# Low halves behind the second scan, another order at the attention's end, rows loaded behind weights, output in three parts

## The diff under test

VectorE takes the low halves of the attention rows (`split_n`) of tiles 1 to 3 of the batches with `prep` "w13" behind the second chunk's scan, not ahead of the first chunk. Around the end of batch 3 the matrix engine sums the statistics between the products of the last tile, VectorE alternates evictions with low halves, and ScalarE normalises the first tile ahead of `modulate2`; two chunks of the third tile are normalised ahead of another `modulate2`; the first feed-forward products wait for fewer evictions. The second tile of rows for the second layer norm has another place, in two parts, with another wait. In the feed-forward part the rows of the next step are loaded behind the first weight load, GpSimd's `combine_h` comes one step earlier, and the output of a step goes out as 1 MB and two times 0.5 MB, each behind its own additions.

```diff
@@ -107,7 +107,7 @@
         hop = place(0, [P, 7, 4, T], F16)
         w13_buf = [place(28 + 7 * i, [P, 2, 14, P], F16) for i in range(3)]
         xh = [place(49 + 8 * i, [P, TC, D]) for i in range(2)]
-        xp = [xa, place(24, [P, TC, D])]
+        xp = [(xa[:, 0:2], xa[:, 2:4]), (place(79, [P, 2, D]), place(174, [P, 2, D]))]
         h_sum = place(65, [P, 7, T])
         gate_b = place(79, [P, 2, T])
         hid_op = [place(kb, [P, 14, T], F16) for kb in (114, 128, 100, 86)]
@@ -185,6 +185,10 @@
         def parts(tile):
 
             return tile.rearrange("p (i l) t -> p l i t", l=2)
+
+        def chunk(tile, i):
+
+            return tile[i // 2][:, i % 2, :] if isinstance(tile, tuple) else tile[:, i, :]
 
         def ln2_source(st, kk, j):
 
@@ -425,9 +429,11 @@
                         if t == TPB - 2:
                             sp.wait_ge(t1_ready, KC * NT)
                         else:
-                            sp.wait_ge(r_ready, KC * (NT - 1))
+                            sp.wait_ge(h1_done, KC * NT)
                         i = t - (TPB - 2)
-                        sp.dma_start(xp[i].rearrange("p a b -> p (a b)"), x1_dram[i]).then_inc(xh_in[i], 16)
+                        for h in range(2):
+                            sp.dma_start(xp[i][h].rearrange("p a b -> p (a b)"), x1_dram[i][:, 2 * D * h:2 * D * (h + 1)]
+                                         ).then_inc(xh_in[i], 16)
                     if prep == "max":
                         if t < TPB - 1:
                             load_block(KC * t + 2)
@@ -503,7 +509,7 @@
 
             for st in range(NS):
                 if st > 0:
-                    sp.wait_ge(y_out[0], 16 * st)
+                    sp.wait_ge(y_out[0], 32 * st)
                     sp.wait_ge(y_out[1], 16 * st)
                 for i in range(2):
                     sp.dma_start(x1[i].rearrange("p a b -> p (a b)"), x1_dram[2 * st + i]).then_inc(x1_in[i], 16)
@@ -513,16 +519,16 @@
                     sp.dma_start(gate_b.rearrange("p h w -> p (h w)"),
                                  gate_b_dram[st // 2].rearrange("(one h) c t w -> one (h c t w)", one=1)
                                  .to_broadcast([P, 2 * T])).then_inc(gate_b_in, 16)
-                if st < NS - 1:
-                    sp.wait_ge(t2_ready, 2 * KC * (st + 1))
-                    for i in range(2):
-                        sp.dma_start(xh[i].rearrange("p a b -> p (a b)"), x1_dram[2 * st + 2 + i]
-                                     ).then_inc(xh_in[i], 16)
                 for half in range(2):
                     hb = 2 * st + half
                     for m in range(HALF):
                         if HALF * hb + m + 3 < NS * HC:
                             load_w13(HALF * hb + m + 3)
+                        if half == 0 and m == 0 and st < NS - 1:
+                            sp.wait_ge(t2_ready, 2 * KC * (st + 1))
+                            for i in range(2):
+                                sp.dma_start(xh[i].rearrange("p a b -> p (a b)"), x1_dram[2 * st + 2 + i]
+                                             ).then_inc(xh_in[i], 16)
                         if hb == 0 and m == 0:
                             store_w2(TPB - 1)
                         if hb == 0 and m == HALF // 2:
@@ -531,11 +537,14 @@
                                 load_w2(r)
                     for r in range(7 * hb + 4, min(7 * hb + 11, 14 * NS)):
                         load_w2(r)
-                sp.wait_ge(y_done, 16 * (st + 1))
-                for i in range(2):
-                    sp.dma_start(out_tiles[2 * st + i], x1[i]).then_inc(y_out[i], 16)
-            for i in range(2):
-                sp.wait_ge(y_out[i], 16 * NS)
+                sp.wait_ge(y_done, 16 * (st + 1) - 2)
+                sp.dma_start(out_tiles[2 * st + 1], x1[1]).then_inc(y_out[1], 16)
+                for tp in range(2):
+                    sp.wait_ge(y_done, 16 * (st + 1) - 1 + tp)
+                    sp.dma_start(out_tiles[2 * st][:, 2 * tp:2 * tp + 2], x1[0][:, 2 * tp:2 * tp + 2]
+                                 ).then_inc(y_out[0], 16)
+            sp.wait_ge(y_out[0], 32 * NS)
+            sp.wait_ge(y_out[1], 16 * NS)
 
 
         @block.gpsimd
@@ -729,7 +738,7 @@
                     hb = 2 * st + half
                     for it in range(2, HALF + 2):
                         hidden_sums(hb, it)
-                        if half == 1 and more and it == 6:
+                        if half == 1 and more and it == 5:
                             combine_h(st + 1, 0)
                     if half == 0 and more:
                         for u in range(2):
@@ -851,9 +860,9 @@
                 halves = stage_h.rearrange("p (i q l w) -> p l i q w", i=7, l=2, w=64)
                 copy(halves[:, 0, 3:7], stage_t.rearrange("p (i q w) -> p i q w", i=4, w=64)).then_inc(prep2_hi, 1)
 
-            def normalise_batch(b, t, n):
-
-                for c in range(KC):
+            def normalise_batch(b, t, n, chunks=range(KC)):
+
+                for c in chunks:
                     act.wait_ge(gn_done, b)
                     if c < KC - 1:
                         act.wait_ge(n_used, (KC - 1) * (n - 1) + c + 1)
@@ -875,14 +884,20 @@
                 for t in range(TPB):
                     n = b * TPB + t
                     if not qkv:
-                        normalise_batch(b, t, n)
+                        if t != 2:
+                            normalise_batch(b, t, n)
                         if t == 0:
+                            act.wait_ge(state_done, KC * NT)
+                            act.wait_ge(out_done, KC * NT)
+                            for j in range(KC):
+                                modulate2(0, 0, j, bank_gap[j])
                             high_h_blocks(0, 0)
                         if t == 1:
-                            act.wait_ge(t2_ready, 2 * KC)
                             high_h_sums(0, 0)
+                            normalise_batch(b, 2, n + 1, (0, 1))
                             for j in range(KC):
                                 modulate2(0, 1, j, j)
+                            normalise_batch(b, 2, n + 1, (2, 3))
                         if t == 2:
                             high_h_blocks(0, 1)
                         if t == TPB - 1:
@@ -920,11 +935,6 @@
                         if c == 2 and wo and t == 0:
 
                             normalise_batch(b, t, n)
-                    if last and t == TPB - 1:
-                        act.wait_ge(state_done, KC * NT)
-                        act.wait_ge(out_done, KC * NT)
-                        for j in range(KC):
-                            modulate2(0, 0, j, bank_gap[j])
                     if prep == "max" and t == 0:
                         copy_mod_rows((GA, SB, CB, GB))
                     if prep == "w13":
@@ -1065,7 +1075,7 @@
             def ln_statistics(tile, stat_sem, var_sem, n):
 
                 for c in range(TC):
-                    nc.vector.bn_stats(stats[:, 6 * c:6 * c + 6], tile[:, c, :]).then_inc(stat_sem, 1)
+                    nc.vector.bn_stats(stats[:, 6 * c:6 * c + 6], chunk(tile, c)).then_inc(stat_sem, 1)
                 dve.wait_ge(stat_sem, (TC + TC) * n + TC)
                 dve.sem_inc(passed, 1)
                 for c in range(TC):
@@ -1076,7 +1086,7 @@
 
             def normalise(dst, tile, done_sem):
                 for c in range(TC):
-                    nc.vector.tensor_scalar(dst[:, c, :], tile[:, c, :], mv[:, 2 * c:2 * c + 1], rstd[:, c:c + 1],
+                    nc.vector.tensor_scalar(chunk(dst, c), chunk(tile, c), mv[:, 2 * c:2 * c + 1], rstd[:, c:c + 1],
                                             ALU.subtract, ALU.mult).then_inc(done_sem, 1)
 
             def low_half(dst, src):
@@ -1262,9 +1272,9 @@
                         scalar=col(scale, S_W2), in1=stage_m[:, 4 * i:4 * i + 4, 0, :], op0=ALU.mult,
                         op1=ALU.subtract).then_inc(mid_lo, 1)
 
-            def split_n(n, t):
-
-                for c in range(KC):
+            def split_n(n, t, chunks=range(KC)):
+
+                for c in chunks:
                     if c < KC - 1:
                         dve.wait_ge(n_used, (KC - 1) * (n - 1) + c + 1)
                     else:
@@ -1274,7 +1284,7 @@
 
             def statistics2(st, u):
 
-                dve.wait_ge(xh_in[u], 16 * (st + 1))
+                dve.wait_ge(xh_in[u], 16 * (st + 2))
                 ln_statistics((xp if st == 0 else xh)[u], ln2_stat, ln2_var, 2 * st + u)
 
             def normalise2(st, u):
@@ -1308,7 +1318,7 @@
                         low_h(0, t // 2, (t % 2,))
                     if prep == "none" and t < TPB - 1:
                         split_n(n + 1, t + 1)
-                    if qkv and wo and t > 0:
+                    if prep == "w2" and t > 0:
                         split_n(n, t)
                     if prep == "max" and t == 0:
                         dve.wait_ge(ln_rstd, 2)
@@ -1340,6 +1350,8 @@
```

(29 more changed lines are left out.)

## The program it belongs to

```python
x = L0_attn_x                                       # (4, 2048, 512), float32
mod = (silu(c) @ wmod).reshape(4, 6, 1, -1)
sa, ca, ga, sb, cb, gb = (mod[:, i] for i in range(6))   # ga, gb kept at least 0.25 from zero
h = layernorm(x) * (1 + ca) + sa
r, k, v = sigmoid(h @ Wr.T), h @ Wk.T, h @ Wv.T
state = cumsum(k * v / clip(scale), axis=1) * scale      # scale = sigmoid(decay) ** position
out = r * state
normed = (out - mean) * rsqrt(var + eps) * gn_weight + gn_bias   # mean, var over a whole batch
x = x + ga * (normed @ Wo.T)
h = layernorm(x) * (1 + cb) + sb
hidden = fwht(silu(h @ W1.T) * (h @ W3.T))          # W1, W3: 2048 x 512
x = x + gb * (hidden @ W2.T)
```

## The kernel as it stood

| | |
|---|---|
| median of 3 runs | 2651.29 us (2648.02 to 2652.03) |
| the profiled execution | 2650.61 us, span 2648.8 us |
| PE busy | 2542.9 us, 96% of the span |
| DVE, ACT, POOL busy | 1798.3 us (68%), 1119.3 us (42%), 1012.9 us (38%) |
| moved by DMA | 348.68 MB, 132 GB/s in the mean |

### One profiled run, no edit

How to read it: one execution, slowest core, us unless ns; L and a number is a source line. 1 busy time by engine, 2 the same in 40 slices (tenths; PEclk the granted TensorE clock), 3 DMA queues, 4 the chain that set the end, 5 groups by cost and what they waited for, 6 DMA issues and landing times.

```text
span 2648.8 us, 37384 instructions
## 1 busy us (share of the span) xinstructions
PE 2542.9 (96%) x14480; PEld 1429.9 (54%) x14480; DVE 1798.3 (68%) x2216; ACT 1119.3 (42%) x1618; POOL 1012.9 (38%) x708
## 2 busy tenths in 40 slices
PE   6998998999988999999999999999999999999998
PEld 2344444444433566475665746556475664746656
DVE  7788787787755767566576666757566675766655
ACT  3234435436445535435343443533444353354432
POOL 0114464464446325233423523433343252334223
PEclk8999999999999999999999999999999999999999
DMA  7232334234545423432532343353243235224321
GB/s 269 101 143 88 112 109 166 92 127 151 183 141 231 163 98 110 181 100 105 192 116 88 123 170 102 101 192 110 91 166 125 98 110 189 98 98 162 116 89 62
DMA packets 102549, 348.68 MB, mean 132 GB/s; under 512 B 7140, under 2 KB 22884, under 8 KB 94568
## 3 DMA queue, kind: packets, MB, share of 16 engines
q1 hardware_dynamic: 102376, 346.29, 37.1%
HBM read 286.47 MB, written 59.79 MB: 131 GB/s over the span
## 4 chain that ended last, share of the span: by engine, by line
PE 69%; POOL 4%; DMA 3%; issue 2%; DVE 1%; ACT 1%; POOLq 0%; DVEq 0%; ACTq 0%
PE bank L1728 13%; PE bank L1732 12%; PE bank L1730 12%; PE bank L1804 7%; PE bank L1802 7%; PE bank L1805 7%; DMA arena<-w_scratch 3%; PE bank L1530 2%; PE bank L1528 2%; PE bank L1529 2%; PE bank L1536 1%; POOL arena L688 1%; PE bank L1691 1%; PE bank L1690 1%; PE bank L1689 1%
## 5 line engine op out<-in xcount | busy, mean ns | idle before, releaser
L1728 PE MATMUL bank<-arena 128*128 128x512 f16 x1792 | 680.7, 380 | 23.3 <-DMA arena<-w_scratch 12.3
L1730 PE MATMUL bank<-arena 128*128 128x512 f16 x1792 | 680.6, 380 | 0.0
L1732 PE MATMUL bank<-arena 128*128 128x512 f16 x1792 | 680.4, 380 | 0.0
L751 ACT ACTIVATE arena<-bank 128x512 f32<-128x512 f32 (+1 forms) x502 | 297.4, 597 | 893.8 <-PE bank L1732 719.5
L1802 PE MATMUL bank<-arena 128*128 128x256 f16 x1792 | 488.5, 273 | 0.0
L1805 PE MATMUL bank<-arena 128*128 128x256 f16 x1792 | 488.5, 273 | 0.0
L1804 PE MATMUL bank<-arena 128*128 128x256 f16 x1792 | 488.4, 273 | 0.0
L751 ACT ACTIVATE arena<-arena 128x512 f16<-128x512 f32 (+4 forms) x392 | 356.5, 950 | 151.3 <-POOL arena L722 59.2
L717 POOL TENSOR_TENSOR arena<-arena 128x512 f32<-128x512 f32 x64 | 95.2, 1487 | 653.3 <-DVE arena L1431 454.3
L1528 PE MATMUL bank<-arena 128*128 128x512 f16 x768 | 297.5, 387 | 43.6 <-DVE arena L1322 25.5
L1728 PEld LDWEIGHTS bank<-arena 128*128 128x128 f16 x1792 | 175.6, 98 | 232.5 <-DMA arena<-w_scratch 15.3
(11 more groups left out here) (155 smaller groups left out, 3683.5 us busy)
## 6 DMA issues: line engine op xcount, KB each, us to landing
arena<-w_scratch SPq DMA_DIRECT2D x128, 896.0 KB, 4.6
arena<-w_scratch SPq DMA_DIRECT2D x112, 512.0 KB, 3.3
arena<-x SPq DMA_DIRECT2D x32, 1024.0 KB, 5.4
arena<-x_scratch SPq DMA_DIRECT2D x32, 1024.0 KB, 8.4
x_scratch<-arena SPq DMA_DIRECT2D x16, 1024.0 KB, 3.9
out<-arena SPq DMA_DIRECT2D x16, 1024.0 KB, 5.5
w_scratch<-arena SPq DMA_DIRECT2D x8, 1792.0 KB, 7.0
arena<-w SPq DMA_DIRECT2D x8, 1024.0 KB, 8.1
```

What stands on the lines that cost most here:

```text
L751: return nc.scalar.activation(dst, src, ACT.Copy, scale=scale)
L1728: nc.tensor.matmul(psum[:, :], buf[:, kk, 2 * w, :], hop[:, h, 2 * kk, :], start=(first and kk == 0), stop=False, skip_group_check=True)
L1730: nc.tensor.matmul(psum[:, :], buf[:, kk, 2 * w, :], hop[:, h, 2 * kk + 1, :], start=False, stop=False, skip_group_check=True)
L1732: end = nc.tensor.matmul(psum[:, :], buf[:, kk, 2 * w + 1, :], hop[:, h, 2 * kk, :], start=False, stop=(last and kk == 1), skip_group_chec ...
```

## Forecast, written ahead of the run

The matrix engine, busy for 96% of the span, was taken as the bound, with gains only where it stands still. 21 + 6 + 15 + 9 + 4 = 55 us, less 5, gave 2601 us, between 2586 and 2622.

## Timing with the edit

Run time went down by 3.2%.

The kernel takes 2564.32 us (median of 4 runs, 2563.94 to 2566.56) against 2651.66 us before in the same comparison (4 runs, 2648.02 to 2652.68): a ratio of 0.9675, 95% interval 0.9658 to 0.9692. That is 87 us less.

A forecast was written before the change was run, and what follows sets the result against it.

The forecast's parts named there:

- low halves out of GpSimd's way: Projections' waits for VectorE's key-value product: about 21 us of 25.5 us gained, and some 6 us from slow matmuls after stalls.
- The attention's end: Waits of 8.9, 4.2 and 2.3 us at the end of the attention: 15 us gained, recovered matmul rate included.
- The feed-forward part: Six waits, 12.3 us in all, for weights queued behind 2 MB of rows: 9 us gained with weights first.
- the strongest way to a slower kernel: Scans meeting GpSimd's work, VectorE about 3 us late in 16 feed-forward halves and six tiles: about 2667 us; slower 0.03.
- The end: After the last addition, 10.1 us to the span's end: only the last 0.5 MB still has to leave, 4 us gained.
- The 5 us taken off for waits that reappear: Whole kernel: 5 us deducted from the summed gain of 55 us for waits expected to reappear elsewhere.

## Review

### Why the prediction was right in direction and too small

The forecast was 2601 us, 50 us less than before; the kernel took 2564 us, 87 us less. The matrix engine stood still less wherever that was expected, so the mechanisms held; three sizes were too small, one of them because a whole group of waits was passed over, and a deduction was not needed. Of the 37 us between forecast and result, 10 lie in the first term below, 4 in the second, 17 in the third and 5 in the deduction.

- **The main cause: low halves out of GpSimd's way, 37 us.** With only these low halves put back ahead of the first chunk, the kernel took 2602.77 us, 38.5 us more than after; the six waits of the matrix engine came back with 25.3 us in all. With the same order, but GpSimd's two subtractions beside it cut to one block each, the waits were 0.3 us and the stage of seven tiles took 304.40 us, as after. So the stall needed both: VectorE's low halves drawn out from 4.36 to 10.66 us by GpSimd, and the awaited product behind them in VectorE's list. The forecast was 21 us of waits and 6 us of slow matmuls behind them. All six waits went, about 25.5 us. The busy time fell by another 11.5 us, from 314.71 to 303.19 us; 10.3 us of this is half rate, 50 matmuls that started 0.43 us apart and not 0.22. Both terms were too small, the second by the forecast's own figures as well: about 3 us at half rate lose 1.5 us, which makes 9 us behind six waits and not 6.
- **The attention's end: 15 us forecast, 19.0 us measured.** 13.2 us of it are waits: before, they were 8.9 and 2.3 us for the last evictions and 4.2 us for low halves, and three for low halves with 2.7 us in all are left. 5.8 us are busy time, 5.2 us of it half rate (granted clock 0.93 before, 1.00 after). The forecast's 15 us is less than the sum of the three waits alone (15.4 us), so the recovered rate that it names had no place in it. This is read from the two traces; the edits in that stretch were not undone one by one, so how it is shared between them stays open.
- **The feed-forward part: 9 us forecast, 25.8 us measured.** This is the step that failed most. The forecast counted only the six waits for weights, and marked them down from 12.3 to 9 us. It put at nothing, without a reason, another 8.7 us in seven waits for ScalarE, which the list of waits before holds as well. By the two traces the 25.8 us are 14.8 us for weights (12.3 us of waits, 1.5 us of half rate behind one of them, and at each some 0.16 us by which the last matmul's record outlasts its turn), 9.3 us for ScalarE (counted the same way, less a wait of 0.5 us that is left), and 1.7 us of half rate behind the wait that ended as this part began. With GpSimd's combination alone put back to step 6 the kernel took 9.1 us more, and these seven waits were back. The forecast had named this very move as the strongest way to a slower kernel: it was to make VectorE late in all 16 halves, and no wait of the matrix engine for VectorE is left in this part. With the rows alone put back ahead of the weights the kernel took 12.0 us more. The two undone moves lengthen this part by 9.2 and 13.2 us; which edits carry the remaining 3.4 us of the 25.8 was not shown by a run.
- **The end: 4 us forecast, 4.3 us measured.** The size was right, but in part by luck: the addition that ended at 2638.7 us, from which the forecast counted 10.1 us to the end, was the last but one. 7.5 us lay behind the last one, and 3.2 us do now.
- **The 5 us taken off for waits that reappear.** None did on that scale; the 2.7 us left at the attention's end are counted above. VectorE's scans did meet GpSimd's work, as feared, and one took 3.84 us instead of 1.28. But behind it VectorE still waited 2.02 us for the matrix engine, so in that tile the stretch lay in slack, and in none of the seven tiles does the matrix engine wait for the key-value product any more.

### What to carry to other kernels

Where one engine is busy for 96% of the span, list its waits and count every line that the change could touch, with no discount for those that seem incidental; then look in the rows for matmuls at half rate behind them, which the busy time hides, and add what they lose (in this kernel six waits of 3.0 to 6.5 us all had such a stretch behind them, and seven of 1.2 us had none). Look at what runs on the neighbour when an operation takes several times its usual length, and move it away from there or behind the product that others wait for. Work put between two steps of one pair on a helper engine delays whatever waits for the pair; put it where that engine stands idle.

### What the runs showed of the hardware

How much VectorE was slowed beside GpSimd went by the kind of its operands. In the kernel before, this low half of attention rows, with both inputs in SBUF, began 0.5 us behind the start of a GpSimd subtraction of 4.51 us and ended 0.5 us behind its end (352.29 us); the same operation takes 0.69 us elsewhere (start, us, engine, line, what, count):

```profile
348.29 4.55 DVE L1083 TENSOR_TENSOR arena<-arena 128x512 f16<-128x512 f32 x1
```

Here is the kernel after, where the scan now meets GpSimd's subtraction (timeline):

```profile
329.00 0.75 DVE L1332 SCALAR_TENSOR_TENSOR arena<-bank,arena 128x512 f32<-128x512 f32 x1 [0.45 <-PE bank L1545]
...
330.11 3.56 POOL L630 TENSOR_TENSOR arena<-arena 128x1536 f16<-128x1536 f32 x1
330.90 3.84 DVE L1345 TENSOR_TENSOR_SCAN arena<-arena 128x512 f32<-128x512 f32 x1 [0.20 <-DVE arena L1337]
333.63 4.99 POOL L633 TENSOR_TENSOR arena<-arena 128x2048 f16<-128x2048 f32 x1
336.77 0.75 DVE L1332 SCALAR_TENSOR_TENSOR arena<-bank,arena 128x512 f32<-128x512 f32 x1 [2.02 <-PE bank L1545]
...
339.36 1.28 DVE L1345 TENSOR_TENSOR_SCAN arena<-arena 128x512 f32<-128x512 f32 x1 [0.20 <-DVE arena L1337]
```

The product at 336.77 us, with one operand in a PSUM bank, takes 0.75 us in the middle of GpSimd's 4.99 us subtraction. The scan at 330.90 us, with both inputs in SBUF, takes 3.84 us beside the other subtraction and ends 1.1 us behind its end; with GpSimd idle it takes 1.28 us.

The Trainium skill, page "SBUF — State Buffer", section "Who interferes with whom", states that "A DVE instruction with two SBUF inputs contends with a GpSimd instruction that reads SBUF", and that one with at most one SBUF input, outside the modes that use both ports, does not. The rows here agree: 3.84 against 1.28 us for the first kind, 0.75 us for the second beside GpSimd's work.

The clock of the matrix engine fell to its half level behind waits of a few microseconds: the kernel before has a mean granted clock of 0.96 in tiles 5 to 11 with six waits of 3.0 to 6.5 us, and with the waits gone it is 1.00. The length of a wait did not settle it alone. These are the 4 us behind three waits for weights in the feed-forward part before, of 2.64, 2.70 and 2.63 us (start and end, length, busy us of PE, PEld, DVE, ACT and POOL with counts, mean granted clock, DMA share, GB/s):

```profile
1316.99:1321.00 4.01, 4.01 (x19) 1.88 (x20) 1.14 (x2) 2.50 (x5) 1.68 (x2) 1.00 0.17 70
1768.20:1772.20 4.00, 4.00 (x19) 1.87 (x20) 1.13 (x2) 2.50 (x5) 1.60 (x2) 1.00 0.20 82
2219.41:2223.40 3.99, 3.99 (x12) 1.49 (x13) 0.00 (x0) 1.92 (x4) 1.67 (x2) 0.59 0.21 86
```

Only the third has a stretch at half rate. What else decided it stays open.
